# Two mixtures of experts: a row buffer of sixteen places, table values read four at a time, spare padding rows written first

### What does this kernel compute?

```python
# layer 0: 8 experts, 2 per token, hidden 256, with biases and GELU
h = jax.nn.gelu(jnp.einsum('ecd,edf->ecf', buf, w1) + b1[:, None, :], approximate=False)
eo = jnp.einsum('ecf,efd->ecd', h, w2) + b2[:, None, :]
out = jnp.zeros_like(xf).at[st].add(eo_flat[slot] * w)
...
# layer 1: 16 experts, 4 per token, hidden 176, SiLU gate, and a shared expert
g = jnp.einsum('th,eih->tei', x, gate_proj)
u = jnp.einsum('th,eih->tei', x, up_proj)
act = jax.nn.silu(g) * u
y = jnp.einsum('tei,ehi,te->th', act, down_proj, combine_w)
```

### What does the change do?

The buffer `XS` has sixteen places instead of eight, and is indexed by the block's number. The tables' values are read for four blocks at once, ahead of the first of them, on TensorE, on VectorE (first mixture) and on the sync engine. The row number of a region's padding is read with the bounds check skipped. The spare blocks' rows (`SPARE`, one DMA for all experts, 532 KB) are written as soon as they are made, ahead of the wait for the tables and of the regions' padding. The limit of four loads under way (`FLIGHT`) stays.

```diff
-    XS_RING, Y_RING, YL_RING, H_RING, FLIGHT, BODY, NTH = 8, 8, 4, 4, 4, 8, 34
+    XS_RING, Y_RING, YL_RING, H_RING, FLIGHT, BODY, NTH = 16, 8, 4, 4, 4, 8, 34
...
     def pads_sp(sp):
         sp.wait_ge(made, MADE)
+        sp.dma_start(rows_dram[SPARE:SPARE + E * 128, :].rearrange("(m p) f -> p m f", p=128), spare_row[:, :, :]).then_inc(padded, 16)
         sp.wait_ge(tables, PADS_AT)
         for e in range(E):
-            at = sp.value_load(pad_row[0:1, e:e + 1], min_val=e * REGION, max_val=e * REGION + TOKENS)
+            at = nc.values_load(pad_row[0:1, e:e + 1], engines=[mybir.EngineType.SP], min_val=e * REGION,
+                                max_val=e * REGION + TOKENS,
+                                skip_runtime_bounds_check_because="a region's first row plus a count of tokens")
             sp.dma_start(rows_dram[bass.ds(at, 128), :], spare_row[:, e, :]).then_inc(padded, 16)
-        sp.dma_start(rows_dram[SPARE:SPARE + E * 128, :].rearrange("(m p) f -> p m f", p=128), spare_row[:, :, :]).then_inc(padded, 16)
...
+    AT_ONCE = 4
+    def read_at(at, engine, table, b, last):
+
+        if b % AT_ONCE == 0 and exists(b):
+            values = nc.values_load_multi_w_load_instructions(table[0:1, b:b + AT_ONCE], engines=[engine],
+                                                              min_val=0, max_val=last,
+                                                              skip_runtime_bounds_check_because=TABLE_BOUND)[1]
+            at.update(zip(range(b, b + AT_ONCE), values))
...
-    def load_sp(sp, b):
+    def load_sp(sp, b, at):
...
         after(sp, target_ready, b - XS_RING + 1)
         after(sp, y_copied if gated else weighed, b - XS_RING + 1)
-        at = nc.values_load(row_at[0:1, b:b + 1], engines=[mybir.EngineType.SP], min_val=0, max_val=SPARE + (E - 1) * 128,
-                            skip_runtime_bounds_check_because="a region's first row plus 128 times the block's number in it")
-        sp.dma_start(XS[:, x % XS_RING, :], rows_dram[bass.ds(at, 128), :]).then_inc(block_loaded[c], 16)
+        sp.dma_start(XS[:, b % XS_RING, :], rows_dram[bass.ds(at, 128), :]).then_inc(block_loaded[c], 16)
...
-        at = {0: expert_at(mybir.EngineType.PE, weights_at, 0, STRIDE)}
+        at = {}
         for u in range(NB + DOWN):
+            read_at(at, mybir.EngineType.PE, weights_at, u, (E - 1) * STRIDE)
             if exists(u):
                 turn_x_pe(eng, u)
...
-            if u > 0 and exists(u):
-                at[u] = expert_at(mybir.EngineType.PE, weights_at, u, STRIDE)
...
-            if exists(u) and not gated:
-                at[u] = expert_at(mybir.EngineType.DVE, bias_at, u, 384)
+            if not gated:
+                read_at(at, mybir.EngineType.DVE, bias_at, u, (E - 1) * 384)
...
+        at = {}
         for b in range(NB):
-            load_sp(eng, b)
+            read_at(at, mybir.EngineType.SP, row_at, b, SPARE + (E - 1) * 128)
+            load_sp(eng, b, at.pop(b))
```

More of the change, by code:

```diff
@@ L1683, in pads_sp @@
         sp.wait_ge(made, MADE)
+        sp.dma_start(rows_dram[SPARE:SPARE + E * 128, :].rearrange("(m p) f -> p m f", p=128), spare_row[:, :, :]).then_inc(padded, 16)
         sp.wait_ge(tables, PADS_AT)
         for e in range(E):
-            at = sp.value_load(pad_row[0:1, e:e + 1], min_val=e * REGION, max_val=e * REGION + TOKENS)
+            at = nc.values_load(pad_row[0:1, e:e + 1], engines=[mybir.EngineType.SP], min_val=e * REGION,
+                                max_val=e * REGION + TOKENS,
+                                skip_runtime_bounds_check_because="a region's first row plus a count of tokens")
             sp.dma_start(rows_dram[bass.ds(at, 128), :], spare_row[:, e, :]).then_inc(padded, 16)
-        sp.dma_start(rows_dram[SPARE:SPARE + E * 128, :].rearrange("(m p) f -> p m f", p=128), spare_row[:, :, :]).then_inc(padded, 16)
     def exists(b):
         return 0 <= b < NB
-    def load_sp(sp, b):
+    AT_ONCE = 4
+    TABLE_BOUND = "made of counts of E - 1 comparisons and of the block's number"
+    def read_at(at, engine, table, b, last):
[5 more added lines that the diff above has]
+    def load_sp(sp, b, at):
         i, x = divmod(b, BODY)
@@ L1708, in turn_x_pe @@
         after(pe, x_copied, b - 1)
[L1709 to L1713, removed]
+        pe.transpose(PS[:, XT_BANK + x % 2, 0:128], XS[:, b % XS_RING, 0:DIM], st.ident[:, :]).then_inc(x_turned, 1)
     def gate_up_pe(pe, b, at):
@@ L1784, in target_dve @@
         y_free(dve, b)
-        dve.tensor_copy(target[:, x % Y_RING:x % Y_RING + 1], XS[:, x % XS_RING, PLACE:PLACE + 1].bitcast(INT32))\
+        dve.tensor_copy(target[:, x % Y_RING:x % Y_RING + 1], XS[:, b % XS_RING, PLACE:PLACE + 1].bitcast(INT32))\
            .then_inc(target_ready, 1)
@@ L1797, in y_act @@
         act.activation(Y[:, x % Y_RING, :], PS[:, Y_BANK + x % 2, 0:DIM], ACT.Copy,
-                       scale=XS[:, x % XS_RING, WEIGHT:ROW]).then_inc(y_copied, 1)
+                       scale=XS[:, b % XS_RING, WEIGHT:ROW]).then_inc(y_copied, 1)
     def weigh_act(act, b):
@@ L1802, in weigh_act @@
         act.wait_ge(y_copied, b + 1)
-        act.activation(Y[:, x % Y_RING, :], Y[:, x % Y_RING, :], ACT.Copy, scale=XS[:, x % XS_RING, WEIGHT:ROW])\
+        act.activation(Y[:, x % Y_RING, :], Y[:, x % Y_RING, :], ACT.Copy, scale=XS[:, b % XS_RING, WEIGHT:ROW])\
            .then_inc(weighed, 1)
```

### Where does the old version spend its time?

One profiled execution on the slowest core, in us unless ns is written; L12 is line 12 of the kernel. 1 busy time (PEld: TensorE's weight loads), 2 busy tenths in 40 slices (PEclk: granted clock), 3 DMA queues, 4 the chain that ended last, 5 costly groups with the idle time before them and its releaser, 6 DMA issues.

```text
span 3307.4 us, 84910 instructions
## 1 busy us (share of the span) xinstructions
PE 2865.3 (87%) x27299; PEld 2275.2 (69%) x27299; DVE 2340.2 (71%) x6546; ACT 1826.0 (55%) x5345; POOL 1603.9 (48%) x1907
## 2 busy tenths in 40 slices
PE   4999979999999999976966999899996776399992
PEld 3666669999999999975754666566664444288871
DVE  6777756777777777777876665689996776455556
ACT  3555558787787787754642444455554332166661
POOL 2222243445545545435642333366664777677761
PEclk8999989999999999988986999899997778699996
DMA  7000000000000000023341000000002111333337
GB/s 213 15 10 13 10 9 6 6 13 15 14 13 15 14 13 12 13 65 83 93 129 39 1 0 0 22 23 22 22 17 72 53 52 56 84 99 99 99 97 276
DMA packets 183671, 157.74 MB, mean 48 GB/s; under 512 B 40944, under 2 KB 159168, under 8 KB 183232
## 3 DMA queue, kind: packets, MB, share of 16 engines
q1 hardware_dynamic: 158016, 101.54, 11.2%
q0 software_dynamic: 25344, 52.35, 4.8%
HBM read 89.79 MB, written 64.01 MB: 47 GB/s over the span
## 4 chain that ended last, share of the span: by engine, by line
PE 65%; DVE 12%; POOL 8%; issue 7%; DMA 4%; ACT 2%; SPq 1%; DVEq 1%; ACTq 0%; POOLq 0%
POOL moe_slots L1518 8%; PE PS L636 6%; PE PS L605 6%; PE PS L1719 6%; PE PS L1735 5%; PE PS L614 3%; PE PS L203 3%; PE PS L227 3%; PE PS L213 2%; PE PS L1727 2%; PE PS L178 2%; PE PS L941 2%; PE PS L593 2%; PE PS L971 2%; DMA moe_XS<-moe_slots 2%
## 5 line engine op out<-in xcount | busy, mean ns | idle before, releaser
L1812 POOL DMA_INDIRECT moe_results<-moe_Y,moe_target x408 | 393.2, 964 | 202.6 <-issue 90.8
L1518 POOL DMA_INDIRECT moe_slots<-moe_rows,moe_where x384 | 380.9, 992 | 156.0 <-issue 112.3
L689 ACT ACTIVATE cross_E<-PS,cross_neg_top 128x128 f32<-128x128 f32 x1024 | 361.0, 371 | 30.0 <-DVE cross_neg_top L749 28.9
L743 DVE TENSOR_REDUCE cross_top<-PS 128x4 f32<-128x512 f32 x256 | 176.8, 690 | 192.1 <-PE PS L605 190.6
L295 ACT ACTIVATE l_E<-l_E 128x512 f32<-128x512 f32 x256 | 161.6, 631 | 234.1 <-DVE l_E L358 232.5
L1719 PE MATMUL PS<-moe_expert_w,moe_xT 128*128 x816 | 290.6, 438 | 0.0
L636 PE MATMUL PS<-cross_B,cross_CT 128*128 128x128 f32 x2048 | 271.6, 276 | 12.2 <-DVE X L771 12.2
L636 PEld LDWEIGHTS PS<-cross_B,cross_CT 128*128 128x128 f32 x2048 | 260.4, 191 | 28.8 <-issue 13.8
L605 PE MATMUL PS<-cross_KVT,cross_QA 128*128 128x128 f32 x2048 | 271.3, 276 | 3.6 <-ACT cross_E L689 2.9
L454 POOL TENSOR_TENSOR l_K_own<-l_K,own 128x512 f32<-128x512 f32 x128 | 132.1, 1039 | 265.1 <-ACT l_K L285 183.8
L1735 PE MATMUL PS<-moe_expert_w,moe_HT 128*128 x1632 | 255.1, 279 | 0.1
(11 more groups left out here) (335 smaller groups left out, 8039.0 us busy)
## 6 DMA issues: line engine op xcount, KB each, us to landing
moe_XS<-moe_slots SPq DMA_DIRECT2D x408, 65.0 KB
moe_expert_w<-moe_results SPq DMA_DIRECT2D x16, 1024.0 KB, 9.8
moe_expert_w<-moe_results SPq DMA_DIRECT2D x16, 512.0 KB, 4.5
moe_results<-moe_Y,moe_target POOLq DMA_INDIRECT x408, 2.4
moe_slots<-moe_rows,moe_where POOLq DMA_INDIRECT x384, 2.3
craw<-in_ctx SPq DMA_DIRECT2D x32, 128.0 KB, 2.8
cross_C<-in_ctx SPq DMA_DIRECT2D x64, 64.0 KB, 2.3
l_cn<-in_ctx SPq DMA_DIRECT2D x16, 256.0 KB, 2.9
```

The source lines that it names most:

```text
L689: act.activation(E[:, u % E_RING, part], PS[:, S_BANK + u % 2, part], ACT.Exp, scale=SCALE, bias=neg_top[:, u % 2, p:p + 1], accum_out=tot ...
L743: dve.tensor_reduce(out=top[:, u % 2, :], in_=by_head(PS[:, S_BANK + u % 2, :]), axis=AX.X, op=ALU.max)\
L1518: pool.indirect_dma_start(out=rows_dram[:, :], out_offset=bass.IndirectOffsetOnAxis(ap=where[:, g % ROWS_RING, j, k:k + 1], axis=0), in_=r ...
L1812: pool.indirect_dma_start(out=y_dram[:, :], out_offset=bass.IndirectOffsetOnAxis(ap=target[:, x % Y_RING:x % Y_RING + 1], axis=0), in_=Y[: ...
```

### What were the times without the change?

| | |
|---|---|
| median of 3 runs | 3307.09 us (3301.55 to 3309.68) |
| profiled execution | 3309.13 us, span 3307.4 us |
| TensorE matmul, VectorE, ScalarE, GpSimd busy | 87%, 71%, 55%, 48% |
| first mixture's block loads issued | 1509.9 to about 1710 us |
| second mixture's block loads issued | 2865.4 to 3235.8 us |
| `moe_XS<-moe_slots` | 408 loads of 65 KB |
| `moe_results<-moe_Y,moe_target` on GpSimd | 408, mean 964 ns |

### What happened to the run time?

The edit saved 0.82% of the run time.

| | before | after |
|---|---|---|
| median | 3307.62 us | 3280.63 us (3274.74 to 3284.04) |
| ratio after to before | | 0.9918, 95% interval 0.9903 to 0.9933 |
| profiled span | 3307.4 us | 3282.3 us |

A forecast was written before the change was run, and what follows sets the result against it. The prediction took waits for row loads, with little reserve in eight places, to hold back the first mixture, and TensorE to bound the second. Terms 4 + 16 + 1 = 21 us gave 3286 us, range 3268 to 3301.

The forecast's parts named there:

- The handover: Before the first mixture's block loads: spare rows written first land while tables are made; some 4 us less.
- The first mixture's blocks: First mixture's block loop: sixteen places remove waits for row loads, 0.12 us less for each of 136 blocks, 16 us.
- TensorE's bound: First mixture's loop: TensorE busy 111.2 of 120 us, 1.33 us a block; with no waits 1.30 to 1.33 expected.
- reserve against a late load: First mixture's row buffer: eight places leave the queue little reserve; sixteen let it run ahead over a late load.
- The second mixture: Its block loop: TensorE busy 100.00 of 100 us, which places or cheaper reads can't shorten; 1 us from its start.
- The strongest other side: Second mixture: four reads in a row hold up TensorE, 68 groups at half a microsecond, 34 us, 3320 us; slower 0.06.

### Why was the prediction right, and where a term was off?

**The main cause.** The eight places of the row buffer set the pace of the first mixture. TensorE turns (transposes) a block, and at the end of its way ScalarE weighs it, that is scales the result; then its place is free. A place goes round in 2.37 us (load issued to block turned), 8.60 us (turned to weighed) and 0.55 us (weighed to the next load), 11.52 us in all, and 11.52 / 8 is the block period of 1.44 us that the trace shows. With sixteen places alone, and neither the reads nor the padding changed, the first mixture, from its first turn to its last store, fell from 201.7 to 180.3 us and the kernel by 20 us of 3303 (ratio 0.9939, 0.9919 to 0.9959). The whole change brought 27 us (0.9918, 0.9903 to 0.9933). The limit of four loads under way, which the change keeps, didn't set the pace: at 1.44 us a block four loads cover 5.8 us, and a load takes 2.37.

**The handover: right.** The prediction took 4 us off because the write of the spare rows, 532 KB, came last ahead of the first block load. From the count of the rows to that load it was 16.2 us and is 11.85; with the padding's change alone 11.81. With sixteen places alone, the padding as before, it was 15.6, so 4 us are known to about half a microsecond. Whether the earlier write did all of it, or the quicker reads ahead of the eight padding writes had a part, wasn't run. What ends last now is the making of the tables. The kernel with the padding's change alone had a ratio of 0.9984 (0.9970 to 0.9998).

**The first mixture's blocks: direction and place right, size too small.** 16 us were predicted, 21.1 came. The failed step is TensorE's bound: 111.2 us busy in 120, over 83.6 blocks, were read as 1.33 us of work a block. With places enough TensorE turns a block each 1.24 us. So busy time taken from a stretch in which the engine keeps waiting was too high, by 0.1 us a block. Part of that is the matmul behind a wait, which is shown longer: the one that turns a block lasts 0.33 us where TensorE stood idle before it and 0.27 without a wait, and its mean went from 0.30 to 0.27 us. The other 0.07 us isn't traced to one matmul. The nine matmuls' records sum to 2.75 us a block before and 2.70 after, so they overlap one another, and they overlap less where the engine waits.

**How the places act: only half right.** They were described as reserve against a late load. That is part of it: a quarter of the blocks before came at 1.23 us or less, and 33 of the 135 gaps between turns were over 1.5 us. But the places bind on average: ten do what sixteen do (180.2 and 180.3 us), and seven instead of eight make the first mixture 51.8 us longer. The part from turned to weighed holds four whole periods and 2.84 to 2.91 us, at every period from 1.24 to 1.85 us, as the pipeline is four blocks deep; so four of the places only cover that depth. With n places the period is about (0.55 + 2.37 + 2.84) / (n - 4). The sum is made from the trace with eight, 1.44 us, and tested with seven: it gives 1.92 us, 1.85 was measured, and the load's way was 2.17 us there. For nine it gives 1.15 us, below the next bound (nine weren't run). So what is saved on the round is divided by four and not by eight. The change of the table reads saves 0.32 us of it, and alone it took 0.07 us off the period and 8.2 us off the first mixture (ratio of the kernel 0.9973, 0.9960 to 0.9985). Not the four values at once do this but the read's new place, ahead of the waits for the buffer: at the blocks where a read of four comes first, weighed to next load was 0.24 us, at the others 0.22, against 0.55 before (a read of one value there wasn't run). The prediction gave the reads nothing; beside sixteen places that is what they bring, 180.6 us against 180.3. Hence the parts alone, 20, 9 and 5 us, sum to more than the 27 us of the whole.

**The new bound.** With ten or sixteen places, with the reads and without, the first mixture takes 180.2 to 180.6 us. TensorE and ScalarE finish earlier, and GpSimd is behind. The prediction had taken TensorE for the next bound. Timeline of the changed kernel, end of the first mixture:

```profile
1680.00 0.40 ACT L1810 ACTIVATE moe_Y<-moe_Y,moe_XS 128x128 f32<-128x128 f32 x1 [0.43 <-DVE moe_Y L1797]
...
1682.45 0.96 POOL L1819 DMA_INDIRECT moe_results<-moe_Y,moe_target  x1 [0.30 <-DMA moe_results<-moe_Y,moe_target]
1683.71 0.95 POOL L1819 DMA_INDIRECT moe_results<-moe_Y,moe_target  x1 [0.30 <-DMA moe_results<-moe_Y,moe_target]
1684.97 0.96 POOL L1819 DMA_INDIRECT moe_results<-moe_Y,moe_target  x1 [0.30 <-issue]
1686.23 0.96 POOL L1819 DMA_INDIRECT moe_results<-moe_Y,moe_target  x1 [0.30 <-issue]
```

The last block is weighed at 1680.4 us, and the last store begins 5.8 us later, at the end of a row of stores 1.26 us apart: 0.96 us each and 0.30 between. Before, the last store came 1.9 us after the last weighing ended. 135 steps of 1.26 us are 170 us, and first to last store is 1686.2 - 1514.4 = 171.8. The places gave all that this engine leaves. TensorE is close behind it: it was busy 60.00 of 60 us at 1.24 us a block (1.26 with sixteen places alone). By an estimate from these rows a quicker store could bring about 4 us here, the 5.8 us of arrears less the 1.9; such a kernel wasn't tried.

**The second mixture: right in that it stays.** 1 us was predicted and 0.8 came (379.5 to 378.7), but no part of the change can be given it: with the padding's change alone, which leaves the loop as it was, it took 378.5 us. TensorE was busy 100.00 of 100 us before and after, with the same 659 matmuls. A block waited there 3.32 us from issue to turn, over a microsecond more than the load needs (2.26 us with seven places), so eight places just sufficed. With seven it took 403.9 us: that stage stood one place from the same bound.

**The strongest other side didn't come.** It was that four reads in a row would hold up TensorE's instruction stream and cost 34 us. There are no four reads: the trace has 102 register loads for 408 blocks, one for four values. It takes 332 ns on TensorE, where one value took 302, and 302 ns on the sync engine, where one took 267. With the change of the reads alone the second mixture took 378.3 us. The half microsecond for each of 68 groups, of which the 34 us were made, came from no row.

**The sum.** Predicted 4 + 16 + 1 = 21 us; in the two traces it is 4.35 + 21.1 + 0.8 = 26.3 us. The traces also hold 1.8 us gained ahead of the change, 1.1 between the second mixture's count and its first turn, and about 4 us lost in an attention between the mixtures, at a mean granted clock of 0.94 instead of 0.96; none of these can be given to the change. So the forecast of 3286 us, against 3280.6 measured, missed by one term, the first mixture's, by 5 us.

The Trainium skill, DMA: Bandwidth & Descriptors, section "Anatomy of one DMA — SWDGE (gpsimd) path", puts the fixed cost of a DMA at about 2.0 us, most of it the receipt of the write. Here block loads of 65 KB through the sync engine's queue, which is another path, took 1.79 us from issue to turn at the quickest and 2.1 us in the median before the change, transfer included. More places covered this time.

### What carries over to other kernels?

For each buffer used in turn, measure how long one place goes round, from load to load, and divide by the places: if that is the block period and blocks are used as soon as they land, the places set the pace. Put whatever needn't wait for the place, such as the read of an address, ahead of that wait. Take the depth of the pipeline that a block goes through off the places first, as one place more or less, or a third of a microsecond of latency, then weighs far more than its share. Two places more may do as much as eight, and what the next engine needs (here GpSimd's 1.26 us a store) is the floor to compare with.

### What did the runs show of the hardware that was not expected?

- A register load from a table takes 302 ns for four values and 267 ns for one, on the sync engine, and 332 and 302 ns on TensorE. The Trainium skill, DMA: Bandwidth & Descriptors, section "Latency and other measured facts", gives a floor of about 600 ns for `tensor_load`; these traces show about half of it, and the measurement decides.
- The bounds check of a register read costs the sync engine about 0.28 us a read: eight read-and-write pairs took 8.59 us with it and 6.32 without.
- One kernel varies with TensorE's clock in stages that have nothing to do with a change: sixteen places alone ran from 3270.55 us at a mean granted clock of 0.930 to 3296.47 us at 0.921, and the attention between the mixtures took 306 us at a mean clock of 0.96 and 310 at 0.94.
